# A prologue with qk products by 64-row halves, one layer norm, and half of its tiles moved between the first scores

**Trace summary.** How to read it: one execution, slowest core, us unless ns; L and a number is a source line. 1 busy time by engine, 2 the same in 40 slices (tenths; PEclk the granted TensorE clock), 3 DMA queues, 4 the chain that set the end, 5 groups by cost and what they waited for, 6 DMA issues and landing times.

```text
span 1002.0 us, 17582 instructions
## 1 busy us (share of the span) xinstructions
PE 952.7 (95%) x5732; PEld 824.8 (82%) x5732; DVE 751.1 (75%) x1181; ACT 503.6 (50%) x853; POOL 571.3 (57%) x609
## 2 busy tenths in 40 slices
PE   5899999999999999999999999999998699999998
PEld 2567988998889888899888888888886588888887
DVE  7647777977978868787787887876776676888776
ACT  3336655656565655556556565664452342433432
POOL 5767668948957866894895786730000342454440
PEclk9999999999999999999999999999999889999999
DMA  5584112211211221121221121101004022222200
GB/s 163 189 288 119 51 38 56 67 38 52 69 41 57 64 53 42 57 62 37 56 72 36 55 65 51 43 14 63 1 1 168 1 84 85 84 85 84 84 1 22
DMA packets 76182, 67.55 MB, mean 67 GB/s; under 512 B 7984, under 2 KB 72768, under 8 KB 76096
## 3 DMA queue, kind: packets, MB, share of 16 engines
q1 hardware_dynamic: 76096, 66.41, 22.2%
HBM read 58.01 MB, written 8.39 MB: 66 GB/s over the span
## 4 chain that ended last, share of the span: by engine, by line
PE 81%; DVE 12%; issue 2%; ACT 2%; DMA 2%; POOL 0%; SPq 0%; DVEq 0%; POOLq 0%
PE sps L1178 27%; PE scp L1193 9%; PE scp L1195 9%; PE scp L1194 9%; PE scp L1381 5%; PE sps L1367 5%; PE wps L1367 4%; PE wps L1219 3%; PE scp L1382 2%; DVE u_sb L903 2%; DMA qk_scratch<-oT 1%; DVE st L868 1%; DVE pt_lo L893 1%; PE sps L1284 1%; PE sps L1304 1%
## 5 line engine op out<-in xcount | busy, mean ns | idle before, releaser
L1193 PE MATMUL scp<-cn,pt_hi 128*128 128x258 f32 (+1 forms) x832 | 239.8, 288 | 3.6 <-DVE pt_lo L893 2.8
L1195 PE MATMUL scp<-cn,pt_lo 128*128 128x258 f32 (+1 forms) x832 | 234.9, 282 | 0.0
L1194 PE MATMUL scp<-cn,pt_hi 128*128 128x256 f32 (+1 forms) x832 | 234.9, 282 | 0.0
L650 ACT ACTIVATE st<-sps 128x512 f32<-128x512 f32 (+1 forms) x208 | 123.6, 594 | 159.2 <-PE sps L1178 158.3
L893 DVE TENSOR_TENSOR pt_lo<-st,pt_hi 128x512 fp32r<-128x512 f32 (+1 forms) x208 | 192.7, 926 | 7.2 <-ACT pt_hi L659 7.2
L868 DVE TENSOR_TENSOR st<-st,mbc 128x512 f32<-128x512 f32 (+1 forms) x208 | 156.6, 753 | 44.6 <-ACT mbc L673 37.3
L1178 PE MATMUL sps<-qk_hi,ct_hi 128*128 128x512 f32 (+1 forms) x416 | 167.8, 403 | 12.9 <-ACT st L650 5.6
L656 ACT ACTIVATE st<-st 128x512 f32<-128x512 f32 (+1 forms) x208 | 130.3, 626 | 93.9 <-DVE st L868 93.3
L1193 PEld LDWEIGHTS scp<-cn,pt_hi 128*128 128x128 f32 (+1 forms) x832 | 156.9, 189 | 13.7 <-DVE pt_lo L893 5.7
L1178 PE MATMUL sps<-qk_hi,ct_lo 128*128 128x512 f32 (+1 forms) x416 | 164.3, 395 | 0.0
L1194 PEld LDWEIGHTS scp<-cn,pt_hi 128*128 128x128 f32 (+1 forms) x832 | 157.3, 189 | 7.5 <-issue 0.2
(11 more groups left out here) (210 smaller groups left out, 1523.1 us busy)
## 6 DMA issues: line engine op xcount, KB each, us to landing
w_raw<-W SPq DMA_DIRECT2D x16, 1024.0 KB, 7.4
raw<-ctx_t SPq DMA_DIRECT2D x96, 128.0 KB, 2.2
raw<-ctx_n SPq DMA_DIRECT2D x96, 128.0 KB, 2.0
raw<-qk_scratch SPq DMA_DIRECT2D x60, 128.0 KB, 2.1
qk_scratch<-oT SPq DMA_DIRECT2D x4, 1024.0 KB, 6.1
qk_scratch<-oT SPq DMA_DIRECT2D x4, 896.0 KB, 4.2
wq_sb<-w_q SPq DMA_DIRECT2D x1, 1024.0 KB, 4.9
wkt_sb<-w_kt SPq DMA_DIRECT2D x1, 1024.0 KB, 7.8
```

What stands on the lines that cost most here:

```text
L650: act.activation(st[0:rows(j), par, j, :], sps[0:rows(j), u % 2, :], ACT.Copy).then_inc(out_ok, 1)
L1193: pe.matmul(scp[:, t, 0:D + 2], hi, cn[0:rows(j), j, 0:D + 2], start=j == 0, stop=False)
L1194: pe.matmul(scp[:, t, 0:D], hi, cn[0:rows(j), j, D + 2:CNW], start=False, stop=False)
L1195: ins = pe.matmul(scp[:, t, 0:D + 2], lo, cn[0:rows(j), j, 0:D + 2], start=False, stop=j == SJ - 1)
```

**Old kernel.**

- median of 3 runs: 1005.5 us (1004.74 to 1005.71)
- profiled execution, its own time: 1003.76 us
- span of the profiled execution: 1002.0 us
- TensorE products busy: 952.7 us (95%)
- VectorE busy: 751.1 us (75%)
- ScalarE busy: 503.6 us (50%)
- GpSimd busy: 571.3 us (57%)
- mean granted clock of TensorE: 0.993

**Computes.**

```python
def reference(x, ctx_1024, ...):
    x = x + xattn(_layernorm(x), ctx_1024, ...)
    x = x + attn(_layernorm(x), ...)
    x = x + ffn(_layernorm(x), ...)

def xattn(x, context, ln_gamma, ln_beta, w_q, w_kv, w_out, b_out, gate):
    xn = layernorm(x) * ln_gamma + ln_beta                # eps 1e-5 in both norms
    q = (xn @ w_q).reshape(B, SQ, 16, 64)
    k, v = split(context @ w_kv)                          # 16 heads of 64 each
    attn = softmax(einsum('bqhd,bkhd->bhqk', q * 64 ** -0.5, k))
    out = einsum('bhqk,bkhd->bqhd', attn, v).reshape(B, SQ, 1024) @ w_out + b_out
    return out * tanh(gate[0])
```

**Modification.** The zero halves of the weights go: each head's product reads its own 64 rows of the weights and of q, and the memsets go with them. One layer norm replaces two, by a formula that puts the second variance into the first. The eight q projections use four other PSUM banks, and the last four of them are interleaved with the first four qk tiles. The qk tiles 4 to 7 are made after the scores of the slots 1, 3, 5 and 7 of the first group. There are four staging buffers instead of two. ScalarE and VectorE split batch 0's part of all eight tiles straight from the staging buffer; GpSimd no longer does that, and the second group's tiles are no longer loaded from HBM. The order of the context loads and of the stores to HBM in the DMA queue is set anew.

```diff
-    if j in (1, 4, 7, 10) and g + 1 < NG:
+    if j in (1, 4, 7, 10) and GPB <= g + 1 < NG:
...
+FIRST_JOBS = [("ctx", w) for w in range(2 * SJ)]
...
+LATE_TILE = {1 + 2 * n: GT + n for n in range(TPB - GT)}
+STAGED = GT
+WRITE_AFTER = {10: 0, 11: 1, 13: 2, 14: 3, 20: 4, 22: 5, 24: 6, 25: 7}
...
         @block.scalar
...
+            def take_qk(t):
+                if t >= STAGED:
+                    act.wait_ge(qk_out[t % STAGED], 16 * (t // STAGED))
+                    act.wait_ge(first_lo, t - STAGED + 1)
                 for dt in range(DT):
                     act.wait_ge(pro_k, DT * t + dt + 1)
-                    act.activation(stage[:, t % 2, :, dt * P:dt * P + Q],
+                    act.activation(stage[t % STAGED][:, :, dt * P:dt * P + Q],
                                    scp[:, 2 * dt, :].rearrange("p (b q) -> p b q", q=Q),
                                    ACT.Copy).then_inc(pro_kc_act, 1)
+
+            def first_high(t):
+                act.wait_ge(pro_kc_act, DT * (t + 1))
+                act.wait_ge(pro_kc_dve, DT * (t + 1))
+                act.activation(first_qk(qk_hi, t), first_stage(t), ACT.Copy).then_inc(first_hi, 1)
...
             for u in range(PASS):
                 slot(0, u, u)
+                if u in LATE_TILE:
+                    take_qk(LATE_TILE[u])
+                    first_high(LATE_TILE[u])
...
-            dve.memset(wkt_hi[Q:P, 0, :, :].bitcast(F32), 0.0).then_inc(pad_ok, 1)
...
-            for r in range(2):
-                src = x_sb if r == 0 else xn
...
+            dve.tensor_scalar(mv[:, :, 1], mv[:, :, 1], 1.0 + EPS, EPS + EPS * EPS, ALU.mult, ALU.add).then_inc(var_ok, 1)
...
+            def first_low(t):
+                dve.wait_ge(first_hi, t + 1)
+                dve.tensor_tensor(first_qk(qk_lo, t), first_stage(t), first_qk(qk_hi, t).bitcast(F32),
+                                  ALU.subtract).then_inc(first_lo, 1)
...
+            def make_qk(t):
+
+                pe.wait_ge(pro_ql, t + 1)
+                pe.wait_ge(wkt_lo_ok, 1 if t < 2 else GT)
                 for dt in range(DT):
...
                     for c, (w, v) in enumerate(((wkt_hi, qT_hi), (wkt_hi, qT_lo), (wkt_lo, qT_hi))):
-                        for par in range(2):
-                            ins = pe.matmul(scp[:, 2 * dt + par, :], w[:, par, t, dt * P:(dt + 1) * P], v[:, t, :],
+                        for par, hr in enumerate(head_rows):
+                            ins = pe.matmul(scp[:, 2 * dt + par, :], w[hr, t, dt * P:(dt + 1) * P], v[hr, t, :],
                                             start=c == 0, stop=c == 2)
                     ins.then_inc(pro_k, 1)
 
+            for t in range(GT):
+                project_q(t)
+            for t in range(GT):
+                make_qk(t)
+                project_q(GT + t)
...
             for u in range(PASS):
                 slot(0, u, u)
+                if u in LATE_TILE:
+                    make_qk(LATE_TILE[u])
```

More of the change, by code:

```diff
@@ L85, in slot_jobs @@
         jobs.append(("ctx", k + UNIT_LEAD))
-    if j in (1, 4, 7, 10) and g + 1 < NG:
+    if j in (1, 4, 7, 10) and GPB <= g + 1 < NG:
         jobs.append(("qk", g + 1, j // 3))
     return jobs
-FIRST_JOBS = [("ctx", w) for w in range(2 * SJ - 2 * GT)]
-LATE_LOADS = [[("ctx", 2 * SJ - 2 * (GT - t) + x) for x in range(2)] for t in range(GT)]
-FIRST_JOBS += [("qk", 0, t) for t in range(GT)] + sum(LATE_LOADS, [])
+FIRST_JOBS = [("ctx", w) for w in range(2 * SJ)]
 JOBS = FIRST_JOBS + [job for k in range(NSLOT) for job in slot_jobs(k)]
 JOB_NO = {job: n for n, job in enumerate(JOBS)}
-LOADS = [job for job in JOBS if job[0:2] != ("qk", 0)]
-LOAD_NO = {job: n for n, job in enumerate(LOADS)}
+LATE_TILE = {1 + 2 * n: GT + n for n in range(TPB - GT)}
+STAGED = GT
+WRITE_AFTER = {10: 0, 11: 1, 13: 2, 14: 3, 20: 4, 22: 5, 24: 6, 25: 7}
 def shift(job, passes):
@@ L138, in build @@
         rstd = sb("rstd", [P, MT])
+        with nc.sbuf_tensor("stage_b", [P, 2, B, 2 * P], F32) as stage_b:
+            pass
         with nc.sbuf_tensor("wv_sb", [P, DT, H * DH], F32) as wv_sb, \
@@ L147, in build @@
             pass
+        with nc.sbuf_tensor("stage_a", [P, 2, B, 2 * P], F32) as stage_a:
+            pass
         h_lo = sb("h_lo", [P, FT, TOK], F32R)
-        stage = oT[:].rearrange("p t (a f) -> p (t a) f", f=2 * P).rearrange("p (s b) f -> p s b f", s=2)
+        stage = [stage_b[:, 0, :, :], stage_b[:, 1, :, :], stage_a[:, 0, :, :], stage_a[:, 1, :, :]]
         wo_sb = sb("wo_sb", [P, HP, D])
@@ L233, in build @@
         wq_sb = psb("wq_sb", [P, DT, H * DH])
[L235 to L238, removed]
         xn = psb("xn", [P, MT, D])
@@ L241, in build @@
         beta_c = psb("beta_c", [P, DT])
+        psb("under_first_scores", [P, SJ * GW - DT * H * DH - MT * D - 2 * DT])
+        wkt_hi = psb("wkt_hi", [P, TPB, D], F32R)
+        wkt_lo = psb("wkt_lo", [P, TPB, D], F32R)
+        qT_hi = psb("qT_hi", [P, TPB, TOK], F32R)
+        qT_lo = psb("qT_lo", [P, TPB, TOK], F32R)
         pro_scope.close()
@@ L275, in build @@
         wkt_hi_ok = sem("wkt_hi_ok")
-        pad_ok = sem("pad_ok")
         wkt_lo_ok = sem("wkt_lo_ok")
@@ L280, in build @@
         raw_in = [sem(f"raw_in{i}") for i in range(RR)]
-        qk_out = [sem(f"qk_out{i}") for i in range(2)]
+        qk_out = [sem(f"qk_out{i}") for i in range(STAGED)]
         ident_ok = sem("ident_ok")
@@ L298, in build @@
         pro_kc_dve = sem("pro_kc_dve")
+        first_hi = sem("first_hi")
+        first_lo = sem("first_lo")
         scores_ok = sem("scores_ok")
@@ L357, in chain_bank, with q_bank, first_qk, first_stage @@
             return [trp[0], trp[1], trp[0], scp[:, MT - 1, :]][m]
+        def q_bank(t):
+            return [trp[0], trp[1], up, wp][t % GT]
+        def first_qk(buf, t):
+            return buf[:, t // GT, :, t % GT * P:(t % GT + 1) * P]
+        def first_stage(t):
+            return stage[t % STAGED][:, 0, :].rearrange("p (d q) -> p d q", d=DT)
         def w_quarter(s, part):
@@ L396, in split_views @@
         def split_views(job, i):
-            r = LOAD_NO[shift(job, 1 if not isinstance(i, int) else i)] % RR
+            r = JOB_NO[shift(job, 1 if not isinstance(i, int) else i)] % RR
             if job[0] == "qk":
@@ L410, in may_split @@
         def may_split(eng, job, i):
-            r = LOAD_NO[shift(job, 1 if not isinstance(i, int) else i)] % RR
-            eng.wait_ge(raw_in[r], linear(i, lambda q: (LOAD_NO[shift(job, q)] // RR + 1) * 16))
+            r = JOB_NO[shift(job, 1 if not isinstance(i, int) else i)] % RR
+            eng.wait_ge(raw_in[r], linear(i, lambda q: (JOB_NO[shift(job, q)] // RR + 1) * 16))
             if job[0] == "qk":
@@ L453, in load_job @@
             def load_job(job, i):
-                no = lambda q: LOAD_NO[shift(job, q)]
-                count = linear(i, lambda q: JOB_NO[LOADS[no(q) - RR]] + 1 if no(q) >= RR else 0)
+                no = lambda q: JOB_NO[shift(job, q)]
+                count = linear(i, lambda q: JOB_NO[JOBS[no(q) - RR]] + 1 if no(q) >= RR else 0)
                 r = no(1 if not isinstance(i, int) else i) % RR
@@ L464, in load_job, with store_qk, qk_stored @@
                     load_qk(count, r, linear(i, lambda q: shift(job, q)[1] * GT + job[2]))
-            for job in FIRST_JOBS[0:2 * (SJ - GT)]:
-                load_job(job, 0)
[L469 to L479, removed]
+            qk_v = qk_dram.rearrange("(b t) p f -> t p b f", t=TPB)
+            def store_qk(t):
+                sp.wait_ge(pro_kc_act, DT * (t + 1))
+                sp.wait_ge(pro_kc_dve, DT * (t + 1))
+                sp.dma_start(qk_v[t, :, 1:B, :], stage[t % STAGED][:, 1:B, :]).then_inc(qk_out[t % STAGED], 16)
+            for n, job in enumerate(FIRST_JOBS):
+                load_job(job, 0)
+                if n in WRITE_AFTER:
+                    store_qk(WRITE_AFTER[n])
+            def qk_stored():
+                for i in range(STAGED):
+                    sp.wait_ge(qk_out[i], 16 * (TPB // STAGED))
             def load_weights():
@@ L496, in load_pass @@
                     if of == 0 and u == SJ:
+                        qk_stored()
                         load_weights()
@@ L564, in split_job @@
                 no = linear(i, lambda q: JOB_NO[shift(job, q)])
[L565 to L573, removed]
                 may_split(pool, job, i)
@@ L615, in _ @@
         def _(act):
-            for r in range(2):
[L618 to L627, removed]
-                act.wait_ge(pro_q, t + 1)
-                act.activation(qT_hi[:, t, :], scp[:, t % GT, :], ACT.Copy,
-                               scale=float(DH) ** -0.5).then_inc(pro_qh, 1)
@@ L632, in _, with q_high @@
[L632 to L636, removed]
+            act.wait_ge(var_ok, 1)
+            act.activation(sd[:], mv[:, :, 1], ACT.Sqrt).then_inc(sd_ok, 1)
+            def q_high(t):
+                act.wait_ge(pro_q, t + 1)
```

(82 more changed lines are left out.)

**Estimate beforehand.** The prediction took TensorE to bound the kernel. First score 20.6 us sooner, less 6.8 us for late tiles and 4.4 for their waits, gave a net gain of 9.4 us: 996 us, range 991.5 to 1003.

**After the run.** Faster: a run takes 1.1% less time than it did.

The changed kernel took 993.96 us (median of 4 runs, 992.81 to 995.27) against 1005.37 us of before in the same comparison: a ratio of 0.9888 with a 95% interval of 0.987 to 0.9905, 11.4 us less.

A forecast was written before the change was run, and what follows sets the result against it.

The forecast's parts named there:

- TensorE is full behind the prologue: From 200 to 300 us TensorE is busy 98.83 of 100 us, so nearly every microsecond won earlier reaches the end.
- the two 64-row halves of a qk tile overlap: In the qk tiles: with some loss, a tile takes about 1.7 us; net gain 9.4 us.
- the loads go one by one at 188 ns: In the qk tiles: weight loads queue, a tile takes 2.3 us, and the gain is 4.6 us (1001 us).
- The sum: First score 20.6 us sooner; late tiles take back 6.8 us and their waits 4.4; net gain 9.4 us.
- The first score: End of the prologue: first score product at 36.8 instead of 57.42 us, 20.6 us sooner.
- the projections: Eight q projections ahead of the scores, 16.8 us.
- the wait for the last tile's evictions: Ahead of the first score: evictions, copy and low part, three to four steps near 0.6 to 0.7 us, about 2.2 us.
- The waits behind the late tiles: Between scores: each of four late tiles holds up the next running maximum, TensorE idle 1.1 us, 4.4 us in all.
- The give-back by the late tiles: Between scores: four late tiles take back 6.8 us and their waits 4.4 us.
- the start of the projections: In the prologue: q projections start near 11 instead of 14.7 us.
- One norm in place of two: At the start: first normalised tile ready at about 7.4 instead of 11.08 us.
- the 14.7: In the kernel before: q projections taken to start at 14.7 us.

**Why the prediction was right.**

**What bounds the kernel.** The prediction took it that TensorE is full behind the prologue, so that time won there reaches the end. It does: at the transposes of slot 14 the changed kernel is 11.57 us ahead (69.80 against 81.37 us in the two chains of waits), at the end 11.4 us (993.96 against 1005.37 us).

**The main cause.** The prediction made the outcome hang on whether the two 64-row halves of a qk tile overlap. They do, and this is the gain: with products over all 128 rows and all else as in the changed kernel, the time was 1002.98 us, 9.0 us more, and a tile took 2.74 instead of 1.59 us. With both products of a pair on the same 64 rows it was 1006.19 us and the tile took 2.96 us. So 64 rows make no product shorter; two products share the time of one when they stand on different rows. The Trainium skill ("TensorE: Matmul & The Clock Gate", Part 3, "Packing small matmuls") says that matmuls on different tile positions of the array, among them different row groups, run concurrently. The traces agree: pairs of products start together, 0.23 us apart, where on the same rows they start 0.47 us apart.

**The weight loads.** The prediction kept a case in which the loads go one by one at 188 ns and a tile takes 2.3 us. It did not come: the two loads of a pair lie in the same 0.19 us on different rows, and took 0.41 us together on the same rows. The Trainium skill ("TensorEngine Tiling (Array Packing)", "Key Properties") has tiles that load weights and multiply in parallel; the trace agrees.

**The sum.** The first score was put at 36.8 us and came at 35.82: a tile was put at 1.7 and took 1.59 us, the projections at 16.8 and took 16.5, the wait for the last tile's evictions at 2.2 and was 1.79. The waits behind the late tiles were put at 1.1 us each and are 1.01 in the timeline. The give-back by the late tiles was put at 11.2 us and is 10.0. All these terms were a little too dear for the change (only the start of the projections was put too early, at 11 instead of 11.13 us), and together they make the 2 us between the 9.4 us forecast and the 11.4 measured.

**The norm.** One norm in place of two was to bring the first normalised tile, and with it the projections, 3.7 us forward. That was right: with two norms put back the first projection started 3.64 us later (14.77 against 11.13 us), and the time rose to 999.1 us. But the start that the prediction gave for the kernel before, 14.7 us, is not in its trace:

```profile
14.02 10.27 PE L1142 MATMUL scp<-xnT,wq_sb 128*128 128x512 f32 x18 [0.86 <-DVE xnT L831]
```

There the first projection starts at 14.02 us, because it waits for the first half of the transposed x alone, and in the changed kernel for both halves. So against the kernel before the projections start 2.9 us sooner and not 3.7. No term of the sum used the 14.7, and the forecast does not change with it. The norm gives a cross-check. With the halves undone but the rest in place, only about 2 us remain of the gain. If the single norm is worth its 3.6 us there too, which was not run, the rest of the new order costs more than it gives with products over all rows.

**Where part of the gain went.** Making four tiles between the scores takes back more than making them ahead would: with all eight tiles ahead of the first score the kernel took 990.8 us, 3.2 us less. Between the scores, VectorE evicts a tile and splits it before it comes to the next running maximum, and TensorE may not overwrite the score bank until then. The prediction counted this wait but did not ask what the other order would cost.

**What the prediction did not say.** It treated the halves as a saving by themselves. They are not: as the only edit to the kernel before they brought 1.5 us (1003.61 against 1005.07 us), because there the stores to HBM that free two staging buffers pace the tiles: the evictions wait 9 to 10 us for them, and once 2.8 us for GpSimd's split out of a buffer. The DMA engines were full there (busy share 1.00 from 45.9 to 58 us), while in the changed kernel the share is 0.81 from 20 to 36 us and 0.65 from 36 to 61. The interleaved projections, the later tiles, two more buffers, the loads that went and the split that left GpSimd can all have helped; which of these does most was not run.

**What to carry to other kernels.**

A product whose weights are half zeros is worth cutting down to its 64 rows when the other 64 rows have work of their own at the same time: count pairs, not products, and check that the two products of a pair, weights and moving operand alike, stand on different rows. Before a stage is made faster, look for what paces it next; here it was above all a store two buffers away, and the same edit was worth 1.5 us alone and 9 us in a prologue that left the stores room. Work slipped between dependent steps costs its own time and also the wait that it puts in front of the next step, so compare it with simply doing it ahead.

**What was not expected of the hardware.**

- The order of the products in the program did not matter. Three products of the upper half and then three of the lower still ran in pairs, and the tile took 1.59 to 1.61 us. The Trainium skill ("TensorE: Matmul & The Clock Gate", Part 3, "The mechanism", on what overlaps) says that matmuls start and end strictly in program order. Here the measurement differs and decides as to the start: a product that stands fourth starts 10 ns behind the first, and ahead of the second and the third. The ends are modelled in these traces and show nothing on this.
- Going from 128-row to 64-row products and back has a price. Products over 64 rows that queue on the same rows come as fast as products over 128 rows, a pair every 0.47 us in both, yet a tile of twelve and the q projection behind it took 4.87 us (2.96 and 1.91) against 4.46 (2.74 and 1.72). The changed kernel pays for this too: the projections between its tiles take 1.91 us.
- The first projection records last about twice as long as later ones (at most 1192 against 592 ns). The granted clock reads 1.00 in the windows there, but the trace has no record of the clock before 14.74 us, where its first one begins, at full clock. The record of 627 ns that runs across this moment is the last long one. In the seven other profiles the records shorten at the first record of the clock too (at 14.98 us with products over all rows, at 17.06 us with both products on the same rows, at 20.43 us with two norms). So this is read here as the lower of TensorE's two levels, 1.2 GHz, up to that moment and 2.4 GHz behind it; before the projections TensorE had done only eight transposes. How long the first eight records take differed by 1.15 us between kernels with the same code there (5.46 to 6.61 us), which sets a floor for what one profile can tell.
